# Expert results added into a table of sums in DRAM, one scatter after another

### What does this kernel compute?

```python
ys = _geglu(xf @ Ws1 + bs1) @ Ws2 + bs2
logits = (xf @ Wr + br) / TAU
top_val, top_idx = jax.lax.top_k(logits, 2)
top_w = jax.nn.softmax(top_val, axis=-1)
onehot = jax.nn.one_hot(top_idx, E, dtype=x.dtype)
w = jnp.einsum('nke,nk->ne', onehot, top_w)
h = jnp.einsum('nd,edh->enh', xf, We1) + be1[:, None, :]
act = _geglu(h)
yE = jnp.einsum('enh,ehd->end', act, We2) + be2[:, None, :]
yr = jnp.einsum('end,ne->nd', yE, w)
return (ys + yr).reshape(B, T, Dm)
```

### Which lines change?

The table `chosen` gives way to `sums`, one row for each token and 128 more for the padding rows. It is first filled with the residual (and zeros), and each scatter adds its rows to it. Two scatters may name the same token, so each waits until the one before it has landed. Padding rows now name one of the 128 extra rows each. The output is one DRAM-to-DRAM copy of the table; the loads, additions and stores by batch go.

```diff
-    chosen = nc.dram_tensor("chosen", [2 * TOKENS, D], F32).ap()
+    sums = nc.dram_tensor("sums", [TOKENS + P, D], F32).ap()
...
+            sp.wait_ge(S["consts"], 1)
+            sp.dma_start(sums[TOKENS:TOKENS + P, :], pad_row[:, 0:D]).then_inc(S["sums_set"], 16)
...
             for k in range(4):
                 load(k, k)
+            sp.wait_ge(S["yS_done"], 4)
+            sp.dma_start(sums[0:TOKENS, :].rearrange("(b p j) d -> p b (j d)", b=B, j=J),
+                         res[:, :, :, :].rearrange("p b j d -> p b (j d)")).then_inc(S["sums_set"], 16)
             with sp.Fori(1, TILES // 4) as turn:
...
             for u in range(4):
                 sp.wait_ge(tile_out[u], 16 * ((TILES - u + 3) // 4))
-            cv = chosen.rearrange("(b p j k) d -> p b (j k d)", b=B, j=J, k=2)
-            for b in range(B):
-                sp.dma_start(ych[:, b, :, :, :].rearrange("p j k d -> p (j k d)"), cv[:, b, :]).then_inc(ych_in[b], 16)
-            ov = out.rearrange("b (p j) d -> p b j d", j=J)
-            for b in range(B):
-                sp.wait_ge(fin_done[b], 1)
-                sp.dma_start(ov[:, b, :, :], fin[:, b, :, :]).then_inc(S["stored"], 16)
-            sp.wait_ge(S["stored"], 16 * B)
+            sp.wait_ge(S["sums_set"], 32)
+            sp.dma_start(out.rearrange("b t d -> (b t) d").rearrange("(p r) d -> p (r d)", p=P),
+                         sums[0:TOKENS, :].rearrange("(p r) d -> p (r d)", p=P)).then_inc(S["stored"], 16)
+            sp.wait_ge(S["stored"], 16)
...
-            g.iota(dest_i[:, :, :, :], [[2 * T, B], [2, J], [1, 2]], base=0, channel_multiplier=2 * J
+            g.iota(dest_i[:, :, :, :], [[T, B], [1, J], [0, 2]], base=0, channel_multiplier=J
                    ).then_inc(S["chain"], 1)
...
-            g.iota(pad_row[:, D + 1:D + 2].bitcast(I32), [[0, 1]], base=NOWHERE, channel_multiplier=0
+            g.iota(pad_row[:, D + 1:D + 2].bitcast(I32), [[0, 1]], base=TOKENS, channel_multiplier=1
                    ).then_inc(S["consts"], 1)
...
                     v = (u - 2) % 4
-                    apart(pool, (S["yt_done"], i - 1), (S["meta_done"], i - 1))
+                    last = (v - 1) % 4
+                    if isinstance(i, int) and i == 2:
+                        before_it = (S["sums_set"], 32)
+                    else:
+                        before_it = (tile_out[last], (i - (3 + last)) * 4 + 16)
+                    apart(pool, (S["yt_done"], i - 1), (S["meta_done"], i - 1), before_it)
                     g.indirect_dma_start(
-                        out=chosen[:, :],
+                        out=sums[:, :],
                         out_offset=bass.IndirectOffsetOnAxis(ap=meta[:, v, 1:2].bitcast(U32), axis=0),
-                        in_=yt[:, v, :], in_offset=None, bounds_check=2 * TOKENS - 1, oob_is_err=False
-                    ).then_inc(tile_out[v], 16)
+                        in_=yt[:, v, :], in_offset=None, bounds_check=TOKENS + P - 1, oob_is_err=True,
+                        compute_op=ALU.add).then_inc(tile_out[v], 16)
...
-            for b in FIN_VECTOR:
-                dve.wait_ge(ych_in[b], 16)
-                v.tensor_tensor(fin[:, b, :, :], ych[:, b, :, 0, :], ych[:, b, :, 1, :], ALU.add).then_inc(S["fin_a"], 1)
-                dve.wait_ge(S["fin_a"], FIN_VECTOR.index(b) + 1)
-                v.tensor_tensor(fin[:, b, :, :], fin[:, b, :, :], res[:, b, :, :], ALU.add).then_inc(fin_done[b], 1)
```

More of the change, by code:

```diff
@@ L35 @@
 MASKED = -float(2 ** 120)
-FIN_VECTOR, FIN_POOL = (0, 1, 3, 4, 6, 7), (2, 5)
 FOLD_BANK = (6, 7, 2, 3, 5, 7, 5, 7)
-NOWHERE = 1 << 20
 def flamingo_block(nc, x, ctx, mask, g_xattn, g_ffn, Wq, Wk, Wv, Wo, bo,
@@ L202, in flamingo_block @@
         yt = sb("yt", [P, 4, D])
-        ych = m_sb[:, :, :, :].rearrange("p b h (q k) -> p b (h q k)", q=1).rearrange(
-            "p b (j k d) -> p b j k d", j=J, k=2)
-        fin = vw_sb[:, 0:B // 2, :, :].rearrange("p b c d -> p (b c d)").rearrange("p (b j d) -> p b j d", b=B, j=J)
         names = """ld_x ld_ctx ld_wq ld_wk ld_wv ld_wo ld_mask ld_bo ld_small ld_wr ld_ws ld_we ld_be
@@ L218, in flamingo_block @@
         tokT_pe tokT_done meta_done hid_done hidT_pe hidT_done y_pe yt_done
-        fin_a fin_pool stored""".split()
+        sums_set stored""".split()
         S = {n: sem(n) for n in names}
@@ L223, in flamingo_block @@
         tile_out = [sem(f"results_scattered{i}") for i in range(4)]
-        fin_done = [sem(f"batch_finished{i}") for i in range(B)]
-        ych_in = [sem(f"choices_loaded{i}") for i in range(B)]
         def steps(eng, body):
```

### What did one profiled run look like?

One profiled execution on the slowest core, in us unless ns is written; L12 is line 12 of the kernel. 1 busy time (PEld: TensorE's weight loads), 2 busy tenths in 40 slices (PEclk: granted clock), 3 DMA queues, 4 the chain that ended last, 5 costly groups with the idle time before them and its releaser, 6 DMA issues.

```text
span 329.4 us, 5847 instructions
## 1 busy us (share of the span) xinstructions
PE 267.0 (81%) x1361; PEld 176.1 (53%) x1362; DVE 182.7 (55%) x545; ACT 124.7 (38%) x290; POOL 134.4 (41%) x194
## 2 busy tenths in 40 slices
PE   7689997687776667904999999999999999999500
PEld 4334565456455633602667676666767667676300
DVE  1747779887888976798633434333342433333133
ACT  3345764356445558500233333332333333332100
POOL 4342124764584556991012333324233332423312
PEclk9699998985987599975999999999999999999855
DMA  7899000110000021211001111111111111110064
GB/s 222 252 405 301 15 1 0 33 35 8 24 32 24 10 57 49 82 32 32 12 16 42 32 33 40 38 33 33 34 40 40 35 36 40 28 36 11 1 223 159
DMA packets 19927, 21.24 MB, mean 64 GB/s; under 512 B 4397, under 2 KB 14690, under 8 KB 19912
## 3 DMA queue, kind: packets, MB, share of 16 engines
q1 hardware_dynamic: 17512, 16.83, 16.8%
q0 software_dynamic: 2400, 4.24, 4.0%
HBM read 14.85 MB, written 6.93 MB: 66 GB/s over the span
## 4 chain that ended last, share of the span: by engine, by line
PE 66%; DVE 17%; DMA 5%; issue 5%; ACT 3%; SPq 1%; POOL 1%; POOLq 0%; DVEq 0%; ACTq 0%
PE bank L1211 11%; PE bank L1194 7%; PE bank L1222 6%; PE bank L1033 6%; PE bank L1196 5%; PE bank L1195 5%; DVE shifted L911 4%; PE bank L1199 3%; PE bank L1204 3%; DMA wv_sb<-in_L_xattn_W_v 2%; PE bank L1213 2%; PE bank L991 2%; DVE gd L757 2%; PE bank L1039 2%; PE bank L1009 2%
## 5 line engine op out<-in xcount | busy, mean ns | idle before, releaser
L440 POOL DMA_INDIRECT chosen<-yt,meta x43 | 41.9, 975 | 106.6 <-ACT yt L634 102.7
L933 DVE COPY hidT<-bank 128x384 f32<-128x384 f32 x43 | 24.0, 558 | 91.3 <-PE bank L1222 91.3
L627 ACT ACTIVATE work<-bank 128x384 f32<-128x384 f32 x43 | 21.1, 490 | 66.3 <-PE bank L1204 66.3
L417 POOL DMA_INDIRECT slots<-payload,slot_i x32 | 32.8, 1025 | 29.1 <-ACT payload L592 20.8
L1211 PE MATMUL bank<-we_sb,hidT 128*128 x258 | 40.2, 292 | 1.5 <-DVE hidT L933 1.5
L1194 PE MATMUL bank<-room,tokT 128*128 x86 | 37.3, 433 | 0.0
L1211 PEld LDWEIGHTS bank<-we_sb,hidT 128*128 128x128 f32 x258 | 32.0, 190 | 9.0 <-issue 9.0
L1196 PE MATMUL bank<-room,tokT 128*128 x86 | 28.9, 337 | 0.0
L1195 PE MATMUL bank<-we_sb,tokT 128*128 x86 | 28.9, 336 | 0.0
L395 POOL TENSOR_TENSOR pr<-ex,srec 128x512 f32<-128x512 f32 x16 | 16.7, 1046 | 25.8 <-DVE srec L738 25.7
L1033 PE MATMUL bank<-room,prT 128*128 (+1 forms) x128 | 25.3, 362 | 2.1 <-ACT prT L536 1.5
(11 more groups left out here) (186 smaller groups left out, 497.4 us busy)
## 6 DMA issues: line engine op xcount, KB each, us to landing
we_sb<-in_L_ffn_We SPq DMA_DIRECT2D x1, 4608.0 KB, 15.9
tok<-slots SPq DMA_DIRECT2D x43, 65.0 KB
room<-chosen SPq DMA_DIRECT2D x8, 256.0 KB, 4.7
room<-in_x SPq DMA_DIRECT2D x1, 1024.0 KB, 8.1
out_dram<-room SPq DMA_DIRECT2D x8, 128.0 KB, 2.2
slots<-pad_row SPq DMA_DIRECT2D x13, 65.0 KB
chosen<-yt,meta POOLq DMA_INDIRECT x43, 2.2
slots<-payload,slot_i POOLq DMA_INDIRECT x32
```

The lines of the kernel that those rows point to most:

```text
L417: g.indirect_dma_start(out=slots[:, :], out_offset=bass.IndirectOffsetOnAxis(ap=slot_i[:, par, j, k:k + 1], axis=0), in_=payload[:, par, j ...
L440: g.indirect_dma_start(out=chosen[:, :], out_offset=bass.IndirectOffsetOnAxis(ap=meta[:, v, 1:2].bitcast(U32), axis=0), in_=yt[:, v, :], i ...
L627: a.activation(gel[:, par, 0:HR], bank[par][:, 0:HR], ACT.Gelu).then_inc(S["gel_done"], 1)
L933: v.tensor_copy(hidT[:, 1 - par, :], bank[6][:, 0:HR]).then_inc(S["hidT_done"], 1)
```

### What were the times without the change?

| | before |
|---|---|
| time, median of 3 runs | 333.06 us (331.82 to 333.68) |
| the profiled execution, its own time | 331.17 us |
| the profiled execution, its span | 329.4 us |
| TensorE busy, whole span | 267.0 us (81%) |
| TensorE busy from 171 to 311 us, the expert tiles | 137.88 of 140 us |
| from 311 us to the end, TensorE / VectorE / GpSimd busy | 0 / 6.18 / 4.07 of 18.4 us |
| scatters of results, GpSimd | 43, mean 975 ns each |

### What was predicted before the run?

Serial adding scatters, not TensorE, were to set the pace: first scatter 172, 42 links of 4.0 = 168, last landing 3.1, giving 343; copy 8.1 and end 2.4 give 353.5, plus 3.7 gives 357. Predicted 355 us, range 329 to 390.

### Did it help?

Run time went up by 9.1%.

| | before | changed |
|---|---|---|
| time, median of all runs | 334.68 us (331.52 to 339.11, 10 runs) | 366.59 us (361.01 to 367.73, 10 runs) |
| the profiled execution, its own time | 331.17 us | 361.17 us |
| its span | 329.4 us | 359.4 us |
| first scatter of results starts | 171.70 us | 172.18 us |
| last scatter of results starts | 311.64 us | 349.84 us |

The ratio is 1.0909, 95% interval 1.082 to 1.0997. Some executions of the kernels here are several us longer, whatever the edit; the ratio leaves them out, and further down kernels are compared by their shortest executions and profiles from the first scatter on.

The account below looks back on a forecast made before the run.

Parts of the forecast that it names:

- TensorE sets the pace before, 3.38 us a tile.: Tile stage before the change: TensorE sets the pace, GpSimd issuing a scatter every 3.38 us, 0.88 us after its yt.
- A link of plain writes would be 3.1 us and hide.: Tile stage: plain scatters in series would need 2.2 + 0.88 = 3.1 us each, just under 3.38, so hidden.
- Adding makes the landing 3.1 us, the link 4.0.: Tile stage: an adding scatter lands after 3.1 us; with 0.88 us each takes 4.0 us, so scatters set the pace.
- the added 0.9 us: Each adding scatter: reading rows before writing costs most of one more flight of about 1.2 us, estimated 0.9 us.
- The padding rows add to it.: Each scatter: padding rows, dropped before, are now written too; no separate size was given.
- Filling the table may cost a microsecond or so.: Before the first scatter: filling may add about a microsecond to 171.70 us, so the first scatter starts at about 172.
- The ring of four absorbs only the first few tiles.: Tile stage: ring buffers of four tiles absorb only the first few slow scatters; 42 at 4.0 us make 168 us.
- The tail becomes 8.1 us of copy and 2.4 us of end.: After the last landing: one 1 MB copy at 8.1 us, like the load of x, then 2.4 us, reaching 353.5.
- The time is 3.7 us above the span.: Whole kernel: the measured median stood 3.7 us above the profiled span before, so 353.5 becomes 357 us.
- the sum of 357 us, given as 355: Whole kernel: the terms sum to 357 us; the stated prediction is 355 us, range 329 to 390.

### Why was the prediction right?

The main cause of the slowdown: each scatter waits until the one before it has landed, and an adding scatter lands so late (3.3 us, and 0.93 us until GpSimd starts the next) that such a link, 4.2 us, is longer than TensorE's 3.38 us per tile. 42 steps at 4.23 us instead of 3.33 (the mean of all, with two short ones at the end) are 37.7 us more; the shorter tail gives 8.2 us back, and the profiled span grew by 30.0 us, from 329.4 to 359.4. With the adding scatters sent in turn to two tables, so that each waits only for the one two before it, the pace was 3.33 us and the median time 323.23 us, where the changed kernel has 366.59; with every wait kept but plain writes in place of additions the pace was 3.375 us and the profiled execution took 324.17 us. (Both kept the shorter tail, so both were faster than the kernel before.) Adding without the wait cost the stage nothing, and the wait without adding 1.8 us.

The prediction, step by step:

- *TensorE sets the pace before, 3.38 us a tile.* Right for the first 40 steps; the last two took 2.64 and 1.96 us, so the mean of all 42 was 3.33 us.
- *A link of plain writes would be 3.1 us and hide.* Right: plain writes in series showed 3.20 us (2.27 landing, 0.93 restart) and hid, with only 0.18 us to spare, except for 1.8 us in the last two steps.
- *Adding makes the landing 3.1 us, the link 4.0.* The mechanism was right, the size was short: a landing of 3.3 us and a restart of 0.93 us, for 4.23 us a tile. Over 42 steps that is 9.7 us too little. The reason given for the added 0.9 us, one more pass of flight for the read, is not what the traces show. Compared over one full tile each, an adding scatter starts its first packet 0.56 us later than a plain one (2.12 against 1.56 us after its start; the instruction on GpSimd is 1.56 us long instead of 0.97), and its packets run for 0.69 us instead of 0.34, as there are 144 instead of 32. From the last packet to the landing it is 0.36 us against 0.35, so no added round trip shows there. What the reading alone costs within the 0.35 us of packets stays open. With the padding dropped, a scatter that moved nothing still sent 144 packets and took 2.7 us to land, where the last, mostly dropped, scatter of the kernel before, with 32, took 2.07. That the estimate came out near the size is therefore partly luck.
- *The padding rows add to it.* A little: 4.3 us over the stage when they were dropped again.
- *Filling the table may cost a microsecond or so.* It landed at 168.4 us, ahead of the first scatter, which started 0.48 us later than before.
- *The ring of four absorbs only the first few tiles.* Right for the time, which counts every link: the second scatter already started 4.34 us after the first, 0.96 us more than TensorE's period of 3.38. TensorE itself kept its own pace until the tenth `yt` (201.74 us), which was 9.25 us ahead of its scatter, and then was held back: from 171 to 311 us it did 664 matmuls instead of 775. What holds it are the loads. They wait for the copies of `meta` that GpSimd makes between scatters, and TensorE waited 14.8 us for them. The profile names `yt` as what 25 of the 43 scatters waited for, but past the first scatter `yt` was not late: from the tenth tile on it was ready 8.6 us or more before its scatter started. The longer copies of `meta` are no second cause either; with two tables in turn they were as long (0.76 us) and held up nothing.
- *The tail becomes 8.1 us of copy and 2.4 us of end.* Too dear: from 353.13 us to the end of the span it was 6.3 us, not 10.5. The copy of 1 MB landed in 5.9 us (2.2 less), and the span ended 0.4 us behind it (2.0 less). The load of x, which served as the copy's measure, ran beside the other first loads, with the DMA engines busy for 75% of the first 9 us; that this made it slower was not tested. The same 1 MB written to the table in the middle of the kernel took 4.9.
- *The time is 3.7 us above the span.* The profiled execution itself took 361.17 us for a span of 359.4, 1.8 us above it; the rest of that 3.7 was the spread between executions.

The errors had different signs: 9.7 us short in the stage, 4.2 us too much in the tail, 1.9 us too much at the end. So the sum of 357 us, given as 355, came near the 361.17 us of the profiled execution by luck as well as by its mechanism.

Two passages of the Trainium skill bear on this. In the Trainium skill, the page "DMA: Bandwidth & Descriptors", section "Rules for kernel authors", says that an accumulating DMA reads its destination and writes it later with nothing holding the bytes in between, so that one must wait for the earlier DMA's semaphore. No run here shows a lost addition, since no two scatters to one table were in flight together, but that rule is what makes the chain a part of this design. The Trainium skill's page "DMA: Bandwidth & Descriptors", section "Anatomy of one DMA — SWDGE (gpsimd) path", puts a small DMA's time down to a fixed cost of about 2 us, mostly the receipt of the last write. The traces agree with the 2 us for plain scatters (2.07 us with next to no row written, 2.25 to 2.27 with all 128), though not with where they go: only 0.35 us lie between the last packet and the landing, and 1.56 us ahead of the first packet; here the measurement decides. For adding ones the measured fixed part is higher, 2.7 us.

### What carries over to other kernels?

A read-modify-write in series turns throughput into latency: compare landing time plus the issuer's restart with the period of the engine that sets the pace. Here 3.20 us against 3.38 cost 1.8 us, all of it at the end, and 4.22 us cost 38 us, so 1 us on each link decided everything. Where the link is too long, let the scatters wait for one further back by giving them separate destinations; two tables restored the full pace here, though the sum of the two tables, left out of that run, would still have to be paid in the tail. And where a row of the profile says that an instruction waited for some result, look up when that instruction's own input was ready: 24 rows here named one that had been ready for 3.75 to 9.3 us.

### What did the runs show of the hardware that was not expected?

- An adding indirect scatter of 128 rows occupies GpSimd for 1.56 us, a plain one for 0.97 to 0.98, whether its rows are written or dropped.
- The next small copy on GpSimd starts 1.0 us after an adding scatter's start, inside its recorded 1.56 us, and takes 0.76 us instead of 0.20; it ends about 1.76 us after the scatter's start, 0.2 us behind the scatter's own record. That the scatter still occupies GpSimd while the copy is recorded is only inferred from the times.
- An adding scatter of 128 rows of 512 bytes goes out as 144 packets, a plain one to the same table as 32; dropping rows does not change the number. Its first packet starts 2.12 us after the instruction's start, against 1.56.
- In the tile stage the DMA engines were busy for 0.24 of the time with adding scatters in series, for 0.13 with plain ones that wrote the same rows at a higher pace, and for 0.30 with adding ones at full pace (two tables). None of this slowed TensorE: with two tables it was busy for all of the 140 us from 171 to 311 and did 784 matmuls, where the kernel before did 775.
- GpSimd needs 0.93 us from the landing it waits for to the start of the next scatter, about three tenths of a plain link.
